# Sparse graph attention: sixteen instead of twenty adjacency tiles packed among the key/value projections

## The diff under test

The packs that stand among the projections are those of tiles 0 to 15, after projection 1 + 9t/8; before they were 0 to 15 after projection 2 + 5t/4 and 16 to 19 after projections 22 to 28. Tiles 16 to 23 (before: 20 to 23) are packed behind the projections. The matmuls of the first sort stand after projection 20 (before: 22), and wait for sixteen tiles instead of seventeen. VectorE sets the diagonal of tile 16 after the first sort's places, and reads the sorted lists after tile 19. GpSimd asks for two tiles of sorted x rows ahead of the stores' landing instead of four.

```diff
-    EARLY = 20
-    BETWEEN = 4
+    EARLY = GT
+    BETWEEN = 8
     FIRST_LATE = EARLY + BETWEEN
...
+    PLACES_AT = 20
+    LISTS_AFTER = 19
...
         def scans(n):
 
-            return [t for t in range(EARLY) if n == (2 + 5 * t // 4 if t < GT else 22 + 2 * (t - GT))]
+            return [t for t in range(EARLY) if n == 1 + 9 * t // 8]
...
-            for t in range(SIDES):
+            for t in range(2):
                 fetch_x(t)
                 asked += 1
             rows_stored()
...
-                if t == GT + 2:
+                if t == GT:
                     pe.wait_ge(rank_ok, 1)
...
-                if GT in scans(n):
+                if n == PLACES_AT:
                     pe.wait_ge(sort_consts, 4)
-                    pe.wait_ge(keys_ok, GT + 1)
+                    pe.wait_ge(keys_ok, GT)
                     places(0)
...
             def scan(t):
 
-                if t + 1 < T:
+                if t + 1 < T and t != GT - 1:
                     itself(t + 1)
                 largest(t)
...
             itself(0)
             for t in range(EARLY):
                 scan(t)
-                if t == GT - 1:
-                    count_degrees(0)
-                if t == GT:
-                    find_places(0)
-            lists(0)
+            count_degrees(0)
+            find_places(0)
+            itself(GT)
             for t in range(EARLY, FIRST_LATE):
                 scan(t)
+                if t == LISTS_AFTER:
+                    lists(0)
```

## What the kernel has to compute

```python
# x: 4096 x 256, adj: 4096 x 4096 of 0 and 1, a one with probability 0.000488; 8 heads, key size 64
adj = jnp.maximum(adjacency_matrix, jnp.eye(n))
keys    = jnp.einsum('nj,hjk->hnk', node_matrix, Wks)
queries = jnp.einsum('nj,hjk->hnk', node_matrix, Wqs)
values  = jnp.einsum('nj,hjk->hnk', node_matrix, Wvs)
atts = jnp.einsum('hqk,hmk->hqm', queries, keys) / key_dim ** 0.5
atts = softmax(atts - 1e16 * (1.0 - adj))
x = layernorm(x + jnp.einsum('hqm,hmk,hko->qo', atts, values, Wo))
```

## The kernel as it stood

| | |
|---|---|
| median of 3 runs | 517.02 us (515.79 to 518.35) |
| the profiled execution's own time | 517.99 us |
| its span | 516.2 us |
| TensorE matmul busy | 407.2 us (79%) |
| VectorE busy | 316.9 us (61%) |
| GpSimd busy | 236.5 us (46%) |
| ScalarE busy | 164.8 us (32%) |
| DMA moved | 150.46 MB, mean 291 GB/s |
| last key/value projection starts | 187.9 us |

### Profiler output for the unedited kernel

One profiled execution on the slowest core, in us unless ns is written; L12 is line 12 of the kernel. 1 busy time (PEld: TensorE's weight loads), 2 busy tenths in 40 slices (PEclk: granted clock), 3 DMA queues, 4 the chain that ended last, 5 costly groups with the idle time before them and its releaser, 6 DMA issues. The chain is left out here.

```text
span 516.2 us, 5411 instructions
## 1 busy us (share of the span) xinstructions
PE 407.2 (79%) x1569; PEld 234.5 (45%) x1582; DVE 316.9 (61%) x801; ACT 164.8 (32%) x481; POOL 236.5 (46%) x226
## 2 busy tenths in 40 slices
PE   5987999978979998687699319497795984399970
PEld 2433444433434443364456117365573752277660
DVE  1103425151450355877997999788996964999930
ACT  2322222221323320032235203434463550223680
POOL 2000000000037125775067778788787777787320
PEclk9998999997989999799799759978998896579995
DMA  9999999999999999999996503887678795757010
GB/s 289 378 413 409 410 412 409 379 321 402 397 412 377 396 394 410 404 407 406 406 338 231 159 7 116 262 272 249 216 243 271 222 311 171 237 185 252 30 40 14
DMA packets 55119, 150.46 MB, mean 291 GB/s; under 512 B 14942, under 2 KB 20062, under 8 KB 55088
## 3 DMA queue, kind: packets, MB, share of 16 engines
q1 hardware_dynamic: 25376, 69.35, 35.0%
q0 software_dynamic: 20640, 59.90, 34.4%
q10 hardware_dynamic: 9072, 20.84, 10.4%
HBM read 137.64 MB, written 21.25 MB: 308 GB/s over the span
## 5 line engine op out<-in xcount | busy, mean ns | idle before, releaser
L469 POOL DMA_INDIRECT arena<-kv_table,near x114 | 126.9, 1113 | 58.6 <-issue 33.8
L545 PE MATMUL bank<-w,xT 128*128 128x512 f32 x256 | 119.3, 611 | 1.6 <-DMA w<-in_L_gnn_Wks_dram 1.6
L598 PE MATMUL bank<-ident,arena 128*128 128x128 f32 x456 | 65.1, 301 | 55.1 <-DVE arena L1042 54.8
L433 POOL DMA_INDIRECT order_table<-rec,rank x32 | 32.5, 1015 | 153.6 <-DVE rank L948 144.4
L598 PEld LDWEIGHTS bank<-ident,arena 128*128 128x128 f32 x456 | 58.5, 157 | 62.9 <-issue 58.7
L996 DVE TENSOR_TENSOR row<-arena,bank 128x1024 f32<-128x1024 f32 (+5 forms) x34 | 65.8, 1935 | 21.6 <-DMA arena<-kv_table,near 16.6
L861 DVE TENSOR_TENSOR arena<-arena,ident 128x128 f32<-128x128 f32 x32 | 9.2, 287 | 110.6 <-DMA arena<-in_adj_dram 110.6
L521 PE MATMUL bank<-arena,digit 128*128 128x512 bf16 x243 | 65.3, 411 | 12.1 <-DVE arena L861 11.2
L583 PE MATMUL bank<-w,xT 128*128 128x512 f32 x128 | 67.9, 656 | 6.3 <-DVE lg L1027 5.3
L545 PEld LDWEIGHTS bank<-w,xT 128*128 128x128 f32 x256 | 48.1, 198 | 50.9 <-issue 50.9
L1042 DVE TENSOR_TENSOR arena<-arena,pr 128x1536 f32<-128x1536 f32 (+2 forms) x48 | 67.0, 1422 | 1.1
(11 more groups left out here) (87 smaller groups left out, 337.7 us busy)
## 6 DMA issues: line engine op xcount, KB each, us to landing
arena<-in_adj_dram SPq DMA_DIRECT2D x128, 512.0 KB, 18.1
kv_table<-row ACTq DMA_DIRECT2D x32, 512.0 KB, 7.4
row_x<-in_x_dram ACTq DMA_DIRECT2D x31, 128.0 KB, 7.1
arena<-kv_table,near POOLq DMA_INDIRECT x114, 5.5
w<-in_L_gnn_Wks_dram SPq DMA_DIRECT2D x2, 256.0 KB, 4.1
w<-in_L_gnn_Wvs_dram SPq DMA_DIRECT2D x2, 256.0 KB, 4.9
w<-in_L_gnn_Wqs_dram SPq DMA_DIRECT2D x2, 256.0 KB, 17.7
wo_sb<-in_L_gnn_Wo_dram SPq DMA_DIRECT2D x1, 512.0 KB, 8.3
```

What stands on the lines that cost most here:

```text
L433: nc.gpsimd.indirect_dma_start(order[:, :], bass.IndirectOffsetOnAxis(ap=rank[:, i:i + 1], axis=0), rec[:, i, :], None).then_inc(order_out ...
L469: nc.gpsimd.indirect_dma_start(gathered(t)[:, a, :], None, kv[:, :], bass.IndirectOffsetOnAxis(ap=near[:, place, 1 + a:2 + a], axis=0), bo ...
L545: last = nc.tensor.matmul(banks[KV + 2 * (n % 2) + j][:], xT[:, n % 2, c, :], w[:, c, j * HK:(j + 1) * HK], start=(c == 0), stop=(c == DC ...
L598: last = nc.tensor.matmul(banks[OT_PS[t % 2]][:, k * P:(k + 1) * P], v[:, a, HK + k * P:HK + (k + 1) * P], ident[:], start=(a == 0 and k = ...
```

## A guess before measuring

Up to 188.3 us the DMA engines and TensorE were taken to run nearly full together. Projections' earlier end, longer way to the first score and earlier gathers gave 517.0 - 11 + 11 - 2 = 515 us, range 507 to 524.

## On the chip

The kernel now needs 1.8% more time.

The changed kernel took 524.79 us, the median of 4 runs (524.31 to 529.85), against 516.66 us before; the ratio is 1.0175 (95% interval 1.0108 to 1.0243). It is slower by about 8 us (whether by more than 2% the interval leaves open). The forecast of 515 us (507 to 524) was wrong in its direction, and the time lies 0.8 us above its range. The profiled execution took 524.67 us, its span is 522.9 us, 6.7 us more than the span before. Busy times hardly moved: TensorE 405.7 us, VectorE 316.9 us, GpSimd 235.8 us, DMA 150.46 MB. The same work stands in another place.

What follows compares the result with a forecast made beforehand.

Steps and rivals of the forecast that it cites:

- TensorE and the DMA engines fall alike in load: Projections: four packs (about 9 us of TensorE) and two tile loads (about 11 us of DMA) leave; end 9 to 13 us earlier.
- the way from there to the first score at 31 us: From the first pack behind the projections to the first score: about 31 us instead of 20.0, first score near 208 us.
- The four packs at 2.2 us: Behind the projections: eight packs now stand there, four more than before, each adding 2.2 us.
- The 4.2 us wait for tile 24: Before the first score: this wait should go, as the load is asked for some 20 us before it is needed.
- the added decoding: Behind the projections: one more decoding, 7.0 us by the last one, part hidden behind two packs that run ahead.
- 2 us to earlier gathers: Scoring: first gather can start about 8 us earlier, leaving DMA freer for tiles 26 to 31; gains about 2 us.
- The way to the other side: Closer packs wait for tiles, projections end only 5 us earlier, VectorE carries two batches: near 523 us; slower by over 0.5%: 0.30.

## Review

### Why the prediction was wrong

The main cause of the 8 us: the change takes four packs and the decoding of their four tiles out of the projections and sets them into the chain of TensorE and VectorE between the last projection and the first score, and its closer spacing of the other packs keeps the projections from giving that time back. The way from the projections' end to the first score grew from 20.0 to 34.5 us. The projections ended only 7.9 us earlier, so the first score came 6.5 us later, and the kernel's span is 6.7 us longer. That the projections gave back so little lies in the closer spacing of the tiles that remained: with the old spacing put back and the moved packs kept, the projections ended 13.5 us earlier than before and the kernel took 518.86 us instead of 524.79. With the closer spacing alone, put into the kernel before, it took 517.83 us, against 516.55 before. Neither half costs much by itself: the packs moved away pay nearly for the longer way if the tiles have time to land, and if the packs aren't moved, 3.3 us of the closer spacing's late projections are swallowed by a wait for tile 24 that goes away. Together they cost 8 us, more than the 2.3 and 1.3 us of the two alone.

Step by step:

- **The forecast said that TensorE and the DMA engines fall alike in load, so that the projections end 9 to 13 us earlier.** This step failed: it left out what the closer spacing does, and the end came 7.9 us earlier. The load did fall, and with the old spacing the end came 13.5 us earlier: about 9 us are the four packs, as forecast, and 3.7 us a term that the forecast did not have, the first sort's matmuls, which before waited 3.0 us for the seventeenth tile (0.8 us for the sixteenth now) with a slower projection behind them (5.1 against 3.6 us). But the load of a whole stretch does not say when each tile is wanted. The closer spacing wants tile 15 by projection 17. TensorE, whose instructions stand in a fixed order, waited 12.4 us for tiles up to 175 us (8.3 before, 8.7 with the old spacing). It had packed tile 15 5.2 us earlier than with the old spacing, but had three projections of about 3.7 us more left.
- **It put the way from there to the first score at 31 us.** It was 34.5. The four packs at 2.2 us were right. Two terms were mis-sized. The 4.2 us wait for tile 24 did vanish, but it was worth about 3.3 us (the fall of the way with the closer spacing alone): in the kernel before, the pack of tile 23 ended only at 197.3 us, inside that wait, and VectorE could not have read its bank sooner. The larger one is the added decoding, "part of it hidden behind two packs that run ahead", which the 31 us hold at about 6.4 us (31 - 20.0 - 8.8 + 4.2). One pack ran ahead (tile 20, closed at 191.0), since the diagonal of tile 21 stands behind the decoding on VectorE; TensorE then stood 6.8 us. The reading of the sorted lists, from 196.9 to 197.8 us, was not counted. With the decoding replaced by four small copies the way was 25.8 us: the decoding cost 8.7 us, none of it was hidden, and about 1.8 us of it is the pack behind TensorE's stand, which took 4.06 us instead of 2.24 at a granted clock of 0.50.
- **It credited 2 us to earlier gathers.** They started later, at 200.7 instead of 198.1 us, behind the lists that VectorE reads only after tile 19. And an earlier start gained nothing: with the lists read ahead of tile 16 the gathers began at 192.2 us, the first score stayed at 214.8 and the kernel took 527.63 us.
- **The three misses** are 3.1 us (11.0 credited, 7.9 found), 3.5 us (31 against 34.5) and 2 us: 8.6 us, which brings 515 to 523.6 us, near the 524.79 measured. That it comes so near is in part luck, as the projections' end differs by up to 5 us between executions of the same instructions.
- **The way to the other side that the forecast named**, tiles not landed in front of the closer packs and two moved batches in VectorE's stretch, with 523 us, is close to what happened: the projections ended 7.9 us earlier where it said 5, and one batch was moved, not two, since tiles 20 to 23 stood behind the projections before too. It was named, but had no term in the sum, though the page before showed TensorE already 12.1 us idle in front of packs under the looser spacing.

On VectorE's side, the Trainium skill (PSUM — Partial Sum Buffer, Engine vs sequencer instructions) states that its queue is strictly first in, first out. This trace agrees: the 0.28 us diagonal of tile 21 started at 197.83 us, behind a decoding that began at 190.13, though TensorE wanted it from 191.4 us. The tile had been loaded by then, as far as a sister trace shows: with this instruction moved ahead of the decoding it ran at 189.5 us without a wait.

Why VectorE's work had been free before: in the changed kernel it is idle for 40.9 us, from 141 to 182.5 us, while TensorE projects. Before, the packs of tiles 16 to 19 stood in that stretch, and their decoding began at 178.6 us and was done 3 us ahead of the projections' end:

```profile
178.56 0.23 DVE L884 TENSOR_SCALAR col<-keys 128x128 int32<-128x128 int32 x1
```

The change took VectorE's work from an idle stretch to the one place where all wait for it.

### What to carry to other kernels

When work is moved out of a full stage, price it on every engine that it drags along: a pack costs TensorE 2.2 us, but every four of them drag 7 us of VectorE, free where VectorE idles and paid in full between two stages (8.7 us here). The spacing of loaded work can have an optimum: too close, and the engine with the fixed order stands for loads with other work behind it; too wide, and the time won ahead of the next stage is lost to the loads that have not landed there (here 524.8, 518.9 and 521.9 us with the last pack after projection 17, 20 and 23). And before trusting a shift of a whole chain, look for one milestone that carries to the end unchanged, here the first score, with 286 to 288 us behind it in every trace.

### What the runs showed of the hardware

Four programs have the same instructions up to the end of the projections (but for the lists that one of them reads at 176 us). They reached that end at 180.4, 180.7, 181.7 and 185.7 us (the one with copied lists), with waits of TensorE for tiles of 12.4, 13.8, 13.5 and 17.5 us. With the DMA engines at a share of 1.02 to 1.03 in most windows, when a tile lands varies by some us, and a fixed order turns that into idle time of TensorE. Its granted clock was lower where it stood more: over 80 to 120 us it was 0.91 in the changed kernel and 0.87 with the lists copied (full is 2.4 GHz, the other level 1.2 GHz), where TensorE was busy 32.5 and 29.6 of 40 us.

A stand of TensorE cost more than its own length. After 6.8 us without a matmul in the changed kernel the granted clock was 0.50 over the 4.06 us of the next pack (1.2 GHz, the lower level), which takes 2.24 us at 1.00.

Starting gathers 8.5 us earlier did not make the kernel faster (527.63 against 524.79 us). The Trainium skill (DMA: Bandwidth & Descriptors, Issuing engines are not separate DMA queues) states that transfers started by different engines run on the same 16 DMA engines and interleave. The trace of the changed kernel agrees as far as it goes: from 220 to 250 us, with tile loads through SyncE's queue and gathers through GpSimd's both under way, the share of the 16 engines stood at 1.02 to 1.03, no higher than from 180 to 190 us, where no gather ran (1.02).
